# Issuing the first sequence's addition, norm, query product and context keys among the last scan products of a one-core decoder block

## The chip, the cores and the metric

The kernel runs on one core of a Trainium2 chip. The metric is device time in microseconds (us) of one execution; lower is better. Five engines run their own instruction streams in order and meet at semaphores: TensorE (PE), VectorE (DVE), ScalarE (ACT), GpSimd (POOL) and SyncE (SP), which here issues nearly all DMAs.

## What is computed

A decoder block for 16 sequences of 256 tokens with 256 features, each of its three parts followed by a layer norm, cut to what matters:

```python
def mixer(x):                                   # x is also its residual
    xh, gate = split(x @ W_in.T + b_in)         # 512 + 512 features
    xh = silu(causal_conv4(xh) + conv_b)
    u = xh @ W_ssm.T + b_ssm                    # 32 states
    s = scan(lambda h, u: (h @ A.T + u * Bv, h' @ Cv), u)     # one number per token
    y = (s[..., None] * xh + Dv * xh) * silu(gate)
    return y @ W_out.T + b_out + x

x = layernorm(x + mixer(x))
x = layernorm(x + cross_attention(x, context))  # 16 heads of 16
x = layernorm(x + experts(x))                   # 8 experts, top 1, capacity 640
```

## The kernel before, in words

There are three stages, each with one program per engine: `mixer_in` (lines 72 to 527), `attend` (530 to 1394) and `experts` (1397 on).

**mixer_in** works on 8 groups of two sequences. PE projects a group (split into high and low parts), ACT and DVE do the convolution and the gates, POOL multiplies `xh` by the gate into the tile `gated`, and PE turns `xh` into scan inputs (`inject`, lines 226 to 234; ACT copies them to `u`, line 355). The scan is done as products with tables of powers: sums at the ends of 16-token chunks (lines 314 to 317), products within chunks (319 to 323), and products of the chunk ends with lag tables (324 to 329); a transpose (331 to 333) and a DVE copy give `s_rows`, which SP stores to DRAM (lines 180 to 184), so that it can be loaded again as a row broadcast over all partitions (`load_s`, line 645). The scan of the first two sequences alone is done earlier, in the middle of the stage, by `first_ends` and `first_scan`, so that the first sequence's output product (`first_out`, lines 271 to 280) can run before the last `inject`. From it DVE makes the first sequence's residual sum `r1` (line 499), its statistics, and, when POOL has taken the power of the variance (line 207), its normed rows `x1` (lines 517 to 521). In DVE's program those come after the copies of the chunk ends (lines 511 to 516), which wait for PE's products of the last group.

**attend** is a pipeline over sequences. In step n the engines do, for sequence n, keys, queries and their way through DRAM; for n-1, the scores and their row maxima; for n-2, scores again transposed, exponentials and weighing; for n-3 and n-4, output product, norm, router and dispatch; and for n+1, the mixer's output product and norm. Within a step, 16 slots h order the work of each engine. PE's `step` (line 961) begins with `scores(n-1)` in slot 0 and one pair of heads in each even slot; DVE reduces each pair to its maxima (line 1303) before PE may write the next. Between them stand `keys(n)` second half in slot 1, the transposes of `x1` (`turn`, slot 3), `queries` (slot 6), `values(n-1)` (slots 8 and 9), `mixer_out(n+1)` (slots 11 and 12) and `keys(n+1)` first half (slot 15). Keys and queries share one PSUM bank, `ps_d`: ACT adds the bias into `kq` (line 1058), splits off a high part (1067), POOL makes the low part (757), SP stores both to DRAM (`store`, line 674) and loads them back in another layout (`keys_in`, `queries_in`, lines 650 to 672); `scores` waits for those loads. POOL also prepares the residual of the next sequence (`residual`, lines 746 to 753), which DVE adds at line 1335.

At the border of the two stages, PE's attend program waits for the whole scan (`st_ready`, line 813) and for `rstd1`, then makes a set-up product (`setup_pe`, lines 815 to 817), on which DVE's line 1187 and, through `settled`, most of SP's DMAs wait. ACT, DVE and POOL have like waits at lines 1051 to 1054, 1184 to 1186 and 741 to 743. Then come steps -1 and 0, in which there are no scores yet: PE does the keys of sequence 0, `turn`, `queries(0)`, `mixer_out(1)` and the first half of `keys(1)`. The first scores are those of sequence 0, at the start of step 1.

Of the kernel before, what the change touches and what calls it, by code (L numbers as in the profile page):

```python
# [12 lines left out]
F32 = mybir.dt.float32  # L13
# [20 lines left out]
L = 16  # L34
# [37 lines left out]
def mixer_in(nc, block, T, PS, sem, c, dram):  # L72
# [64 lines left out]
    def _(sp):  # L137
# [42 lines left out]
        sp.wait_ge(st_ready, 2)  # L180
        for cq in range(4):
            sp.dma_start(dram["scan"].rearrange("b (q c i) -> q b c i", q=4, c=4)[cq],
                         c["s_rows"][B * cq:B * (cq + 1), :].rearrange("p (c n) -> p c n", c=4)[:, :, 0:L]
                         ).then_inc(c["scan_out"], 16)
# [25 lines left out]
    def _(pe):  # L210
# [101 lines left out]
        pe.wait_ge(u_ready, NG)  # L312
        pe.wait_ge(gate_ready, MH * NG)
        for q in range(Q4):
            mm = pe.matmul(ps_gate[:, 0, 0:NC * B], w_end[:, q].rearrange("p r n -> p (r n)"),
                           u[:, q].rearrange("p c b -> p (c b)"), start=(q == 0), stop=(q == Q4 - 1))
        mm.then_inc(end_mm, 1)

        uc = u[:].rearrange("p q (cq c4) b -> p q c4 cq b", c4=4)
        for c4 in range(4):  # L320
            for q in range(Q4):
                pe.matmul(ps_xh[NS * c4:NS * (c4 + 1), 0, 0:4 * B], w_loc[:, q, :], uc[:, q, c4],
                          start=(q == 0), stop=False, skip_group_check=True)
        pe.wait_ge(ends_ready, 2)
        for lag in range(4):
            mm = pe.matmul(ps_xh[:, 0, lag * B:4 * B], w_lag[:, lag].rearrange("p c n -> p (c n)"),
                           ends[:, 0:4 - lag, :].rearrange("p c b -> p (c b)"),
                           start=False, stop=(lag == 3), skip_group_check=True)
        mm.then_inc(s_mm, 1)

        pe.wait_ge(s_ready, 2)
        pe.transpose(ps_gate[0:4 * B, 0, 0:P], s_all[:].rearrange("p c b -> p (c b)"), c["eye"][:]
                     ).then_inc(st_mm, 1)
# [59 lines left out]
    def _(dve):  # L393
# [117 lines left out]
        dve.wait_ge(end_mm, 2)  # L511
        for c4 in range(4):
            rows = slice(NS * c4, NS * (c4 + 1))
            last = nc.vector.tensor_copy(ends[rows], ps_gate[rows, 0, 0:NC * B].rearrange(
                "p (cq c4 b) -> p c4 cq b", c4=4, b=B)[:, c4])
        last.then_inc(ends_ready, 1)
# [13 lines left out]
def attend(nc, block, T, PS, sem, c, dram):  # L530
# [100 lines left out]
    def _(sp):  # L631
# [49 lines left out]
        sp.wait_ge(c["st_mm"], 2)  # L681
        sp.wait_ge(c["scaled"], 5)
        sp.wait_ge(s["rstd1"], 1)
# [3 lines left out]
        sp.wait_ge(c["scan_out"], 128)  # L687

        def step(n, p):
            first = isinstance(n, int) and n < 0  # L690
            if on(n, -2) and not first:
                load_s(n + 2, p)
# [11 lines left out]
            if on(n, 0):  # L704
# [6 lines left out]
                store(n, p, 1, s["q_split"], q_st)  # L711
                keys_in(n, p, 0)
# [1148 lines left out]
```

## Time and profile before

| | us |
|---|---|
| median of 3 runs | 869.91 (869.25 to 873.31) |
| the profiled execution, its own time | 871.27 |
| its span in the profile | 869.5 |
| TensorE busy, of the span | 800.4 (92%) |
| VectorE busy | 609.1 (70%) |
| ScalarE busy | 400.6 (46%) |
| GpSimd busy | 353.1 (41%) |

The profile splits the span into 40 slices of 21.7 us. `mixer_in` fills about the first six and a half of them, `attend` runs from about 141 us to beyond 600 us, and `experts` fills the rest. The line of PE and the line of its granted clock (PEclk, tenths of full speed) show where TensorE had gaps or ran slower: at the very start, in slices 7 to 9, around the border of attend and experts, and at the end.

```profile
PE   8998987889998999999999999885899999999995
...
PEclk9999998689999999999999999897899999999999
```

Times below are from the start of the span. A busy engine is not always the one that sets the pace: what counts in a stretch is which wait ended last there. In a timeline row, the brackets at its end hold the engine's idle time before it and what ended that. Ends of matmul groups are modelled, so that groups overlap by a few hundredths.

### The profile page before, as it was taken

Reading aid. Unit: us, or ns where it says so; the run is one execution under the profiler, and the core shown is the slowest. Engines: PE = TensorE matmul, PEld = TensorE weight load, DVE = VectorE, ACT = ScalarE, POOL = GpSimd, SP = SyncE. Lnnn points to the kernel's source line nnn. Section 1 sums busy time; section 2 is a strip of 40 time slices with the busy share of each in tenths; the row PEclk is TensorE's granted clock in tenths of the full one; section 3 lists DMA queues with packets and bytes.
Section 4 is the critical chain, followed back from the end, with each engine's and each line's share of the span. In section 5 each row is a group of like instructions: output and inputs, shape, how many; then the busy total and the mean of one; then the engine's idle time right before and its main releaser. Section 6 shows DMA issues by size and latency. Waiting matters only on the chain. (4 is left out here: it accounts for less than half of the span.)

```text
span 869.5 us, 16600 instructions
## 1 busy us (share of the span) xinstructions
PE 800.4 (92%) x5754; PEld 628.8 (72%) x5754; DVE 609.1 (70%) x1456; ACT 400.6 (46%) x644; POOL 353.1 (41%) x292
## 2 busy tenths in 40 slices
PE   8998987889998999999999999885899999999995
PEld 6776765556666767676666666544899999999994
DVE  5889883455788888888888887645266666666754
ACT  5665652135555655555655556452334234423420
POOL 1332442323255444455544453215331454255335
PEclk9999998689999999999999999897899999999999
DMA  4101931454454445465445444131512432343201
GB/s 135 49 27 48 289 106 45 140 152 130 123 169 154 115 148 159 137 172 156 124 135 174 125 143 147 56 116 44 169 51 91 129 120 86 107 146 98 79 1 49
DMA packets 76081, 100.93 MB, mean 116 GB/s; under 512 B 11065, under 2 KB 63522, under 8 KB 76024
## 3 DMA queue, kind: packets, MB, share of 16 engines
q1 hardware_dynamic: 72568, 92.06, 35.2%
q0 software_dynamic: 3456, 8.13, 2.6%
q8 instruction: 33, 0.54, 0.3%
q14 instruction: 24, 0.20, 0.1%
HBM read 65.47 MB, written 35.74 MB: 116 GB/s over the span
## 5 line engine op out<-in xcount | busy, mean ns | idle before, releaser
L1303 DVE TENSOR_REDUCE nmax<-ps_m 128x4 f32<-128x1024 f32 x128 | 156.6, 1224 | 49.7 <-PE ps_m L881 41.8
L1101 ACT ACTIVATE pt<-ps_a 128x1024 f32<-128x1024 f32 x128 | 131.8, 1030 | 76.6 <-PE ps_a L891 51.9
L1576 ACT ACTIVATE hid<-ps_h 128x640 fp32r<-128x640 f32 x64 | 45.2, 706 | 147.1 <-PE ps_h L1504 147.1
L1504 PE MATMUL ps_h<-xt,w_hi 128*128 128x320 f32 x512 | 101.5, 321 | 1.0 <-DVE xt L1591 1.0
L1686 POOL DMA_INDIRECT out_rows<-gated,token x40 | 50.2, 1254 | 91.4 <-issue 91.4
L1641 DVE SCALAR_TENSOR_TENSOR hid<-ps_h,hid 128x640 fp32r<-128x640 f32 x64 | 52.8, 825 | 49.2 <-ACT hid L1576 48.7
L881 PE MATMUL ps_m<-kst,qst 48*128 48x256 f32 x512 | 66.4, 338 | 19.8 <-DVE nmax L1303 15.8
L757 POOL TENSOR_TENSOR half<-kq,half 128x512 fp32r<-128x512 f32 x32 | 41.7, 1302 | 103.2 <-ACT half L1067 103.2
L1504 PEld LDWEIGHTS ps_h<-xt,w_hi 128*128 128x128 f32 x512 | 80.6, 193 | 4.1 <-DVE hid L1641 2.8
L1518 PE MATMUL ps_y<-w,hid 128*128 128x512 f32 x320 | 80.3, 393 | 0.8 <-DVE gated L1659 0.8
L881 PEld LDWEIGHTS ps_m<-kst,qst 48*128 48x128 f32 x512 | 39.6, 191 | 52.8 <-issue 25.8
L194 POOL TENSOR_TENSOR gated<-xh,sgate 128x512 f32<-128x512 f32 x32 | 41.9, 1311 | 87.0 <-ACT xh L350 86.9
L453 DVE SCALAR_TENSOR_TENSOR conv<-ps_xh,taps,conv 128x510 f32<-128x510 f32 (+2 forms) x96 | 71.7, 747 | 3.4
L906 PE MATMUL ps_o<-pt,vals 128*32 128x256 f32 x1024 | 70.5, 394 | 1.1 <-ACT pt L1101 1.1
L1518 PEld LDWEIGHTS ps_y<-w,hid 128*128 128x128 f32 x320 | 57.7, 189 | 11.3 <-DVE gated L1659 1.0
L844 PE MATMUL ps_d<-w_out_sb,y 128*128 128x256 f32 x240 | 60.4, 397 | 1.1 <-ACT kq L1058 1.0
L1504 PE MATMUL ps_h<-xt,w_lo 128*128 128x320 f32 x256 | 59.2, 313 | 0.0
L891 PE MATMUL ps_a<-qst,kst 49*128 49x256 f32 x512 | 53.6, 287 | 2.4 <-ACT pt L1101 2.2
L791 POOL DMA_INDIRECT rows_dram<-pay,dest x32 | 35.1, 1096 | 40.8 <-DVE dest L1269 34.2
L844 PEld LDWEIGHTS ps_d<-w_out_sb,y 128*128 128x128 f32 x240 | 44.8, 196 | 9.4 <-issue 2.2
L1680 POOL TENSOR_TENSOR w<-gated,w 128x2048 fp32r<-128x2048 f32 x8 | 38.9, 4868 | 26.3 <-ACT w L1562 26.1
L1524 PEld LDWEIGHTS ps_y<-w,hid 128*128 128x128 f32 x320 | 43.0, 190 | 4.4 <-DVE hid L1641 1.9
(211 smaller groups left out, 1617.2 us busy)
## 6 DMA issues: line engine op xcount, KB each, us to landing
halves_dram<-half SPq DMA_DIRECT2D x64, 256.0 KB, 2.5
gated<-in_w SPq DMA_DIRECT2D x16, 1024.0 KB, 5.3
kst<-halves_dram SPq DMA_DIRECT2D x64, 128.0 KB, 2.6
qst<-halves_dram SPq DMA_DIRECT2D x64, 128.0 KB, 2.9
rows_dram<-blank SPq DMA_DIRECT2D x1, 5160.0 KB, 21.0
gated<-rows_dram SPq DMA_DIRECT2D x7, 645.0 KB, 4.1
x_raw<-in_x_t SPq DMA_DIRECT2D x8, 512.0 KB, 4.0
xres<-in_x SPq DMA_DIRECT2D x16, 256.0 KB, 4.1
```

Source lines behind the costliest of these rows:

```text
L453: op = nc.vector.scalar_tensor_tensor(out[:, :, late:S], ps[:, :, 0:S - late], taps[:, m, k:k + 1], out[:, :, late:S], ALU.mult, ALU.add)
L844: mm = pe.matmul(ps_d[:, t * D:(t + 1) * D], y[:, m, t * P:(t + 1) * P], w["out"][:, m, :], start=(m == 0), stop=(m == MH - 1), skip_group ...
L881: mm = pe.matmul(ps_m[:, side, t, :], qst[base:base + MR, p, k, t * P:(t + 1) * P], kst[base:base + MR, p, k, :], start=True, stop=True, s ...
L891: mm = pe.matmul(ps_a[:, side, t, :], kst[base:base + MR + 1, p, k, t * P:(t + 1) * P], qst[base:base + MR + 1, p, k, :], start=True, stop ...
L906: mm = pe.matmul(ps_o[VW * i:VW * (i + 1), g, :], vals[:, p, t, h, :], pt[:, h // 2 % 4, h % 2, t, :], start=(t == 0), stop=(t == KT - 1), ...
L1101: nc.scalar.activation(pt[:, k % 4].rearrange("p s t q -> p (s t q)"), ps_a[:].rearrange("p s t q -> p (s t q)"), ACT.Exp).then_inc(s["exp ...
L1303: nc.vector.tensor_reduce(nmax[:, q, :, :, h // 2].rearrange("p t s -> p s t"), ps_m[:], AX.X, ALU.max, negate=True).then_inc(s["max_done" ...
L1504: mm = pe.matmul(ps_h[:, f % 2, c2, 0:HC], w1[a][:, p, k, f * P:(f + 1) * P], xt[:, b, p, k, c2 * HC:(c2 + 1) * HC], start=(n == 0 and k = ...
L1518: pe.matmul(ps_y[:, (p + t) % 2, 0:2 * D], hid[:, HI, f, t * P:(t + 1) * P], w2[:, p, f].rearrange("p a d -> p (a d)"), start=(f == 0), st ...
L1576: nc.scalar.activation(hid[:, HI, f, :].rearrange("p (c n) -> p c n", c=2), ps_h[:, f % 2, :, 0:HC], ACT.Relu).then_inc(s["hid_hi"], 1)
L1641: nc.vector.scalar_tensor_tensor(hid[:, LO, f, :].rearrange("p (c n) -> p c n", c=2), ps_h[:, f % 2, :, 0:HC], 0.0, hid[:, HI, f, :].rearr ...
L1686: nc.gpsimd.indirect_dma_start(out=dram["out"], out_offset=bass.IndirectOffsetOnAxis(ap=token[:, p, t:t + 1], axis=0), in_=new[:, p, t, :] ...
```

## The change

What PE does at the border is put in another order, and the scan's last products become functions that attend's programs call. In `first_step`, PE issues keys of sequence 0, the chunk ends, the products within chunks, the set-up product, `turn` of sequence 0, the lag products, `queries(0)`, the scan's transpose, `mixer_out(1)` and the first half of `keys(1)`. The second half of `keys(1)`, the transposes of `x1` and `queries(1)`, which stood in slots 1, 3 and 6 of step 1 among the scores of sequence 0, now stand ahead of that step's first scores. On DVE the norm of sequence 0 comes ahead of the copies of the chunk ends, and `y` of sequence 1 (line 1321) directly behind them. On SP the store of the scan moves behind the stores of keys and queries of sequence 0, and `load_s(2)` behind `queries_in`; the waits for the whole scan at the head of attend's programs fall away. Two PSUM banks change places. From step 2 on nothing is changed.

```diff
 
     ps_xh = PS("ps_xh", [P, 4, 512], F32)
     ps_gate = PS("ps_gate", [P, 2, 512], F32)
+    ps_set = PS("ps_set", [P, 512], F32)
     ps_u = PS("ps_u", [P, 512], F32)
-    ps_set = PS("ps_set", [P, 512], F32)
...
-        sp.wait_ge(st_ready, 2)
-        for cq in range(4):
...
+        def late_store(sp):
+            sp.wait_ge(st_ready, 2)
...
+        c["late_store"] = late_store
...
-        pe.wait_ge(u_ready, NG)
-        pe.wait_ge(gate_ready, MH * NG)
...
+        def late_ends(pe):
+            pe.wait_ge(u_ready, NG)
...
+            mm.then_inc(end_mm, 1)
+
+        def late_local(pe):
...
+        def late_lags(pe):
+            pe.wait_ge(ends_ready, 2)
...
+        def late_turn(pe):
+            pe.wait_ge(s_ready, 2)
...
-        dve.wait_ge(end_mm, 2)
...
         dve.wait_ge(s["rstd1"], 1)
...
-        dve.wait_ge(s_mm, 2)
-        nc.vector.tensor_copy(s_all[:], ps_xh[:, 0, 0:4 * B].rearrange("p (c b) -> p c b", b=B)).then_inc(s_ready, 1)
-        dve.wait_ge(st_mm, 2)
-        nc.vector.tensor_copy(c["s_rows"][:], ps_gate[0:4 * B, 0, 0:P]).then_inc(st_ready, 1)
-        dve.wait_ge(st_ready, 2)
+
+        def late_ends_out(dve):
...
+        def late_states(dve):
+            dve.wait_ge(s_mm, 2)
...
+        def late_rows(dve):
+            dve.wait_ge(st_mm, 2)
...
+        c["late_ends_out"], c["late_states"], c["late_rows"] = late_ends_out, late_states, late_rows
         dve.wait_ge(gated_done, MH * NG)
...
-    def run(eng, step, end=B + 4):
-
-        for n in range(-1, FIRST):
+    def run(eng, step, end=B + 4, start=-1):
...
-        sp.wait_ge(c["st_mm"], 2)
         sp.wait_ge(c["scaled"], 5)
-        sp.wait_ge(s["rstd1"], 1)
+        sp.wait_ge(s["x1_done"], 1)
+        sp.wait_ge(s["k_mm"], 1)
...
-        sp.wait_ge(c["scan_out"], 128)
-
         def step(n, p):
             first = isinstance(n, int) and n < 0
-            if on(n, -2) and not first:
+            start = isinstance(n, int) and n == 0
+            if on(n, -2) and not first and not start:
                 load_s(n + 2, p)
...
                 store(n, p, 0, s["k_split"], k_st)
                 store(n, p, 1, s["q_split"], q_st)
+                if start:
+                    c["late_store"](sp)
                 keys_in(n, p, 0)
...
             if on(n, 0):
                 queries_in(n, p, 0)
+            if start:
+                sp.wait_ge(c["scan_out"], 128)
+                load_s(2, 0)
...
-        pool.wait_ge(c["st_mm"], 2)
-        pool.wait_ge(c["st_ready"], 2)
...
+        def keep_x1(j):
+            pool.wait_ge(s["x1_done"], j + 1)
...
+            if isinstance(n, int) and n == 0:
+                pool.wait_ge(s["vo_row"], 1)
+                keep_x1(0)
...
-            if on(n, -1):
-                if isinstance(n, int) and n == -1:
-                    pool.wait_ge(s["vo_row"], 1)
-                else:
-                    pool.wait_ge(s["var1_ready"], n + 2)
-                    nc.gpsimd.tensor_tensor(ve1[:], ve1[:], power[:], ALU.pow).then_inc(s["rstd1"], 1)
-                pool.wait_ge(s["x1_done"], n + 2)
-                nc.gpsimd.tensor_tensor(gated[:, 0:KT, bass.ds((n + 1) * S, S)], x1[:],
-                                        c["b_o"][:, None, :].to_broadcast([P, KT, D]), ALU.add
-                                        ).then_inc(s["x1_kept"], 1)
+            if on(n, -1) and not (isinstance(n, int) and n == -1):
+                pool.wait_ge(s["var1_ready"], n + 2)
+                nc.gpsimd.tensor_tensor(ve1[:], ve1[:], power[:], ALU.pow).then_inc(s["rstd1"], 1)
+                keep_x1(n + 1)
...
-        pe.wait_ge(c["st_ready"], 2)
-        pe.wait_ge(s["rstd1"], 1)
-        for k in range(KD):
-            mm = pe.matmul(ps_e[:, 0:D], c["bv_rep"][:, k, :], w["o"][:, k, :], start=(k == 0), stop=(k == KD - 1))
-        mm.then_inc(s["setup_pe"], 1)
...
+        def first_step():
+            keys(0, 0, 0)
+            keys(0, 0, 1)
+            c["late_ends"](pe)
+            c["late_local"](pe)
+            for k in range(KD):
+                mm = pe.matmul(ps_e[:, 0:D], c["bv_rep"][:, k, :], w["o"][:, k, :], start=(k == 0), stop=(k == KD - 1))
+            mm.then_inc(s["setup_pe"], 1)
+            pe.wait_ge(s["k_out"], 1)
+            pe.wait_ge(s["x1_done"], 1)
+            turn(ps_d, x1, s["x1t_mm"])
+            c["late_lags"](pe)
+            pe.wait_ge(c["scaled"], 5)
+            queries(0, 0)
+            queries(0, 1)
+            c["late_turn"](pe)
+            mixer_out(1, 0)
+            mixer_out(1, 1)
+            keys(1, 1, 0)
+
         def step(n, p):
             q = 1 - p
+            second = isinstance(n, int) and n == 1
+            if second:
+                keys(1, 1, 1)
+                pe.wait_ge(s["setup_dve"], 2)
+                pe.wait_ge(s["vo_row"], 1)
+                pe.wait_ge(s["ones_in"], 32)
+                pe.wait_ge(c["st_ready"], 2)
+                pe.wait_ge(s["k_out"], 2)
+                pe.wait_ge(s["x1_done"], 2)
+                turn(ps_d, x1, s["x1t_mm"])
+                queries(1, 0)
+                queries(1, 1)
...
-                if h == 1 and on(n, 0):
+                if h == 1 and on(n, 0) and not second:
                     keys(n, p, 1)
-                if h == 2 and isinstance(n, int) and n == 0:
-                    pe.wait_ge(s["setup_dve"], 2)
-                    pe.wait_ge(c["scaled"], 5)
-                    pe.wait_ge(s["vo_row"], 1)
...
-                if h == 3 and on(n, 0):
+                if h == 3 and on(n, 0) and not second:
...
-                if h == 6 and on(n, 0):
+                if h == 6 and on(n, 0) and not second:
...
-        run(pe, step, B + 1)
+        first_step()
+        run(pe, step, B + 1, 1)
...
-        act.wait_ge(c["st_mm"], 2)
-        act.wait_ge(c["st_ready"], 2)
-        act.wait_ge(s["rstd1"], 1)
...
-        dve.wait_ge(c["scaled"], 5)
-        dve.wait_ge(s["rstd1"], 1)
+        c["late_ends_out"](dve)
+        dve.wait_ge(s_in[1], 16)
+        for m in range(MH):
+            op = nc.vector.scalar_tensor_tensor(y[:, m, :], sb[:, 1], c["d_col"][:, m:m + 1], gated[:, m, S:2 * S],
+                                                ALU.add, ALU.mult)
+        op.then_inc(s["y_done"], 1)
+        c["late_states"](dve)
         dve.wait_ge(s["setup_pe"], 1)
         nc.vector.tensor_tensor(c["b_o"][:], c["b_o"][:], ps_e[:, 0:D], ALU.add).then_inc(s["vo_row"], 1)
...
-                if h == 7 and on(n, -1) and not first:
+                if h == 7 and on(n, -1) and not first and not (isinstance(n, int) and n == 0):
```

## Rows read from the trace of the kernel before

**Rows 1.** Windows view: length, busy us of PE, PEld, DVE, ACT, POOL; PEclk, DMA share, GB/s

```profile
144.00:145.00 1.00, 0.00 (x0) 0.00 (x0) 1.00 (x4) 0.97 (x3) 0.00 (x0) 1.00 0.09 25
...
146.00:147.00 1.00, 0.33 (x3) 0.01 (x1) 0.00 (x0) 0.59 (x1) 0.39 (x1) 0.50 0.71 233
...
300.00:350.00 50.00, 48.30 (x403) 34.98 (x402) 41.32 (x112) 27.78 (x50) 25.25 (x24) 1.00 0.51 154
```

**Rows 2.** Timeline of TensorE at the border; start, duration, engine, line, operation, count

```profile
133.68 1.08 PE L232 MATMUL ps_u<-xh,w_ssm 128*32 128x128 f32 x32
135.25 1.99 PE L315 MATMUL ps_gate<-u,w_end 128*128 128x256 f32 x8 [0.49 <-ACT u L355]
137.18 1.39 PE L322 MATMUL ps_xh<-u,w_loc 128*32 128x64 f32 x32
138.50 1.07 PE L326 MATMUL ps_xh<-ends,w_lag 128*128 128x64 f32 x8
...
140.60 1.10 PE L816 MATMUL ps_e<-w_o_sb,bv_rep_sb 128*128 128x256 f32 x4 [0.42 <-issue]
141.54 1.89 PE L824 MATMUL ps_d<-ctx,w_k_sb 128*128 128x256 f32 x8
145.56 0.75 PE L852 MATMUL ps_d<-eye,x 128*128 128x128 f32 x4 [2.13 <-DMA kst<-ones_r]
146.99 3.78 PE L859 MATMUL ps_d<-x1t,w_q_sb 128*128 128x256 f32 x8 [0.68 <-ACT x1t L1120]
151.79 5.85 PE L844 MATMUL ps_d<-w_out_sb,y 128*128 128x256 f32 x16 [1.02 <-ACT kq L1058]
...
161.03 0.51 PE L881 MATMUL ps_m<-kst,qst 48*128 48x256 f32 x4 [1.41 <-DMA qst<-halves_dram]
```

**Rows 3.** Timeline of TensorE in step 1 and at the start of step 2

```profile
164.88 0.80 PE L881 MATMUL ps_m<-kst,qst 48*128 48x256 f32 x4 [0.24 <-DVE nmax L1303]
167.00 0.80 PE L881 MATMUL ps_m<-kst,qst 48*128 48x256 f32 x4 [1.32 <-DVE nmax L1303]
167.73 3.78 PE L859 MATMUL ps_d<-x1t,w_q_sb 128*128 128x256 f32 x8
171.44 0.79 PE L881 MATMUL ps_m<-kst,qst 48*128 48x256 f32 x4
172.44 3.78 PE L833 MATMUL ps_d<-w_v_sb,ctx 128*128 128x256 f32 x8 [0.21 <-ACT kq L1058]
...
176.94 1.97 PE L844 MATMUL ps_d<-w_out_sb,y 128*128 128x256 f32 x8
...
184.60 0.50 PE L881 MATMUL ps_m<-kst,qst 48*128 48x256 f32 x4 [1.37 <-DVE nmax L1303]
```

**Rows 4.** Timeline of ScalarE: copy of the turned x1, and query bias of sequence 0

```profile
146.35 0.59 ACT L1120 COPY x1t<-ps_d 128x512 f32<-128x512 f32 x1 [1.31 <-PE ps_d L852]
150.81 0.84 ACT L1058 ACTIVATE kq<-ps_d,bq 128x256 f32<-128x256 f32 x2 [3.87 <-PE ps_d L859]
```

**Rows 5.** Timeline of VectorE at the border

```profile
133.79 0.69 DVE L499 TENSOR_TENSOR r<-ps,x2b 128x512 f32<-128x512 f32 x1 [3.14 <-PE ps L277]
...
137.28 0.92 DVE L514 COPY ends<-ps_gate 32x64 f32<-32x64 f32 x4 [1.53 <-PE ps_gate L315]
...
157.69 0.69 DVE L1335 TENSOR_TENSOR r<-ps_d,x2b 128x512 f32<-128x512 f32 x1 [12.43 <-PE ps_d L844]
...
160.55 0.73 DVE L1347 TENSOR_SCALAR x<-r,mv,ve 128x256 f32<-128x256 f32 x2 [0.83 <-POOL ve L800]
```

**Rows 6.** Timeline of GpSimd: end of the residual of sequence 1

```profile
154.95 1.26 POOL L753 TENSOR_TENSOR x2b<-x2b,xres 128x512 f32<-128x512 f32 x1
```

**Rows 7.** Timeline of SyncE's DMA issues: store of the scan, queries of sequence 0

```profile
140.53 1.75 SPq L182 DMA_DIRECT2D scan_dram<-s_rows  x4
...
153.67 0.87 SPq L678 DMA_DIRECT2D halves_dram<-half  x2
...
156.58 1.75 SPq L671 DMA_DIRECT2D qst<-halves_dram  x4
```

More of the change, by code:

```diff
@@ L324, in _ @@
[L324 to L333, printed above, removed]
+        def late_ends(pe):
+            pe.wait_ge(u_ready, NG)
+            pe.wait_ge(gate_ready, MH * NG)
+            for q in range(Q4):
+                mm = pe.matmul(ps_gate[:, 0, 0:NC * B], w_end[:, q].rearrange("p r n -> p (r n)"),
+                               u[:, q].rearrange("p c b -> p (c b)"), start=(q == 0), stop=(q == Q4 - 1))
+            mm.then_inc(end_mm, 1)
@@ new lines, in late_local @@
+        def late_local(pe):
+            uc = u[:].rearrange("p q (cq c4) b -> p q c4 cq b", c4=4)
+            for c4 in range(4):
+                for q in range(Q4):
+                    pe.matmul(ps_xh[NS * c4:NS * (c4 + 1), 0, 0:4 * B], w_loc[:, q, :], uc[:, q, c4],
+                              start=(q == 0), stop=False, skip_group_check=True)
+        def late_lags(pe):
+            pe.wait_ge(ends_ready, 2)
+            for lag in range(4):
+                mm = pe.matmul(ps_xh[:, 0, lag * B:4 * B], w_lag[:, lag].rearrange("p c n -> p (c n)"),
+                               ends[:, 0:4 - lag, :].rearrange("p c b -> p (c b)"),
+                               start=False, stop=(lag == 3), skip_group_check=True)
+            mm.then_inc(s_mm, 1)
@@ L510, in _ @@
         nc.vector.tensor_scalar(c["ve1"][:], c["mv1"][:, :, 1], EPS, None, ALU.add).then_inc(s["var1_ready"], 1)
-        dve.wait_ge(end_mm, 2)
[L512 to L516, printed above, removed]
         dve.wait_ge(s["rstd1"], 1)
@@ L521, in _ @@
         op.then_inc(s["x1_done"], 1)
-        dve.wait_ge(s_mm, 2)
-        nc.vector.tensor_copy(s_all[:], ps_xh[:, 0, 0:4 * B].rearrange("p (c b) -> p c b", b=B)).then_inc(s_ready, 1)
-        dve.wait_ge(st_mm, 2)
-        nc.vector.tensor_copy(c["s_rows"][:], ps_gate[0:4 * B, 0, 0:P]).then_inc(st_ready, 1)
-        dve.wait_ge(st_ready, 2)
+        def late_ends_out(dve):
+            dve.wait_ge(end_mm, 2)
+            for c4 in range(4):
+                rows = slice(NS * c4, NS * (c4 + 1))
+                last = nc.vector.tensor_copy(ends[rows], ps_gate[rows, 0, 0:NC * B].rearrange(
+                    "p (cq c4 b) -> p c4 cq b", c4=4, b=B)[:, c4])
+            last.then_inc(ends_ready, 1)
+        def late_states(dve):
+            dve.wait_ge(s_mm, 2)
+            nc.vector.tensor_copy(s_all[:], ps_xh[:, 0, 0:4 * B].rearrange("p (c b) -> p c b", b=B)).then_inc(s_ready, 1)
+        def late_rows(dve):
+            dve.wait_ge(st_mm, 2)
+            nc.vector.tensor_copy(c["s_rows"][:], ps_gate[0:4 * B, 0, 0:P]).then_inc(st_ready, 1)
+        c["late_ends_out"], c["late_states"], c["late_rows"] = late_ends_out, late_states, late_rows
         dve.wait_ge(gated_done, MH * NG)
@@ L593, in attend @@
     FIRST, LAST = 6, B - 3
-    def run(eng, step, end=B + 4):
-        for n in range(-1, FIRST):
+    def run(eng, step, end=B + 4, start=-1):
+        for n in range(start, FIRST):
             step(n, n % 2)
```

23 lines of the change are left out of this document (11 added, 12 removed).

## The prediction

> **What bounds the kernel now.** I read the busy lines of the page first: TensorE is busy for 92% of the span, and in the steady steps nearly always (48.30 of 50 us [rows 1]). There, time that is gained ahead of a step stays gained: no later transfer or engine is shown waiting for a fixed moment. The border of the two stages is the opposite, so I went to the windows and then to the timelines. There PE stands still for whole microseconds (0.00 busy in 144 to 145), while the first keys go through ScalarE, and right after it the granted clock falls to 0.50, the lower of its two levels, 1.2 GHz [rows 1]. The reader should see in the timeline of TensorE that from the last `inject` (133.68, 1.08 us, so to 134.76) to the first scores (161.03) each piece waits for one on another engine. Among them are two groups that run at the lower clock: `queries(0)` takes 3.78 us, and `mixer_out(1)`, half of it slow, 5.85 us; eight like products take 1.97 to 1.99 us at full clock [rows 2, 3]. The first scores are released last by the load of the queries [rows 2]. From there, step 1 takes 184.60 - 161.03 = 23.57 us [rows 2, 3], much of it at the lower clock: four score products take 0.80 us instead of 0.50 [rows 3].
>
> **Part 1: from the last inject to mixer_out(1).** The same PE instructions run in another order; none is added. Keys of sequence 0 need `r1`, which ends at 133.79 + 0.69 = 134.48 [rows 5], so they start at 134.76, with the bank free. Then follow, with the durations of their rows, keys 1.89, chunk ends 1.99, products within chunks 1.39, set-up 1.10, `turn` 0.75, lag products 1.07 [rows 2] and queries 1.97 at full clock (by the eight products of [rows 3]; PE would have no idle time before them). The sum is 10.16; neighbouring groups overlap by about 0.1 in the rows, six times, so 9.6: queries end at 144.3. The covers: `turn` begins at about 140.7 and needs `x1` and the key bias. DVE no longer stops for the chunk ends in between, and from the residual sum to the end of `x1` sequence 1 took 160.55 + 0.73 - 157.69 = 3.59 [rows 5], so `x1` is there at 137.4; the bias, 0.84 [rows 4] behind keys, at 137.5. The copies of the chunk ends (0.92 [rows 5]) end at 139.5 and lag products start at 141.4. The copy of the turned `x1` (0.59 [rows 4]) lies beside the lag products (1.07). The scan's transpose lies beside the query bias. If one of these covers fails, its own duration, below 1 us, comes on top. Behind queries come the bias, 0.04 + 0.84, and 0.14 to PE (150.81 + 0.84 to 151.79 [rows 2, 4]): `mixer_out(1)` starts at 145.3 instead of 151.79, 6.5 us earlier. PE then has had one gap of a microsecond, no more, so I take its 16 products at full clock, 2 x 1.97 = 3.9 instead of 5.85. It ends at 149.2.
>
> **What is late next.** The residual sum of sequence 1 also needs POOL's `x2b`. From the query bias to its end it took 154.95 + 1.26 - 150.81 = 5.40 [rows 4, 6]; from 144.35 that gives 149.75. So the sum starts at 149.8, held back by 0.5, and 7.9 us earlier than at 157.69. The load for it is issued behind the set-up product, about 141, before the point where the kernel now issues its late loads, and has 6 us. POOL's `keep_x1` moves from ahead of the key split to behind it; it ends before the query split can begin.
>
> **Part 2: from the residual sum to the first scores.** Keys of sequence 1 start at 149.8 + 0.69 + about 0.1 = 150.6 and end at 152.5. The bias ends at 153.4, and so does `x1` (149.8 + 3.59). `turn` (0.75), copy (0.04 + 0.59) and a handshake bring `queries(1)` to 154.95; now they stand ahead of the scores, not among them. At full clock they end at 156.9, at half clock (3.78) at 158.7. In this stretch PE has some 3 us of work in 5.7 us, spread over three gaps. In the profile such a stretch is what stood ahead of the fall at 146 [rows 1], so I take half clock here.
>
> **The other path to these scores is SP's queue.** The store of the query halves followed the query bias by 153.67 - 150.81 = 2.86, and from that store to the first scores it took 161.03 - 153.67 = 7.36 [rows 2, 4, 7], with `keys_in` and `queries_in` (1.75 for four) in it. Now the scan's four stores, 1.75 [rows 7], come between: 144.35 + 2.86 + 7.36 + 1.85 = 156.4. Moved behind `queries_in` are the wait for those stores and `load_s(2)`; what is queued behind them is the second half of keys and queries, needed in the fifth pair of scores, 8 us later. The lower bound of this store's cost is nothing (156.4 lies under 156.9), the upper bound its 1.75, if PE came in at full clock and the loads landed late. I take nothing. So the first scores come at 158.7 instead of 161.03: **2.3 us** gained (4.1 at full clock).
>
> **Part 3: step 1.** Taking `queries(1)` out of it saves 4.44 - 2.12 = 2.3 (the pair with queries behind it, 167.00 to 171.44, against the pair without, 164.88 to 167.00), and the wait of `values` for the query bias, 0.21 [rows 3]. Keys and `turn` stood beside DVE's reductions there and save nothing. The rest of the step I leave at its present speed, half clock included: **2.5 us**. From step 2 on the programs are the same, so I count nothing.
>
> **The sum.** 2.3 + 2.5 = 4.8 us. The profiled execution took 871.27 (span 869.5); 4.8 less is 866.5. The median of the runs is 1.36 under that execution, so the prediction is 869.91 - 4.8 = 865.1. A measurement of this kernel can tell about 0.5%, 4.35 us, from no change; the limit is 865.6, and my forecast lies close to it.
>
> **The clock, by row and by rule.** The rows show it at 0.50 behind gaps, and show the price, 3.78 against 1.97 for eight products. In the Trainium skill, TensorE: Matmul & The Clock Gate, section "Part 1: The HAM clock gate", the throttled state is the default and only activity lifts it; it adds that the gate does not start with the kernel, so that the place of a rise differs from run to run. By that rule the thinned-out scores of step 1 speak against this change: the half clock of step 1 could last through more of its products, which is the third case below. One profiled execution cannot show that spread.
>
> **The rivals.**
> - *Full clock.* It stays up from 134.76 on, as the dense order of PE's work would have it. Then the first scores come at 156.9 (4.1), and step 1 gains 2.5, 1.8 in `values` and 4 x 0.3 in the scores: about 9.6, or 860.3. Against it: the gaps of part 2, and a step that begins with four pairs of scores alone.
> - *Given back in step 1.* The gains of 2.3 and 2.5 come, but the stretch that lifted the clock by 176.94 now lacks its queries, and the two `mixer_out(2)` groups run at 3.78 instead of 1.97: 3.6 back, 1.2 left, 868.7. For it: before, the lift came only after `queries(1)` and `values` in a row [rows 3].
> - *Slower: PE at half clock from `mixer_out(1)` on, in front of scores it now blocks.* In its new place PE must go through keys, `turn` and queries of sequence 1 before the first scores. At half clock: `mixer_out` 7.56 from 145.3 to 152.9, sum and handshake 0.8, keys 3.78 to 157.5, bias 0.9, `turn` some 1.2, copy 0.7, queries 3.78: 164.1. That is 3.1 later than 161.03; 2.5 comes back in step 1, 3.6 goes on `mixer_out(2)` and some 0.9 on the keys behind it: 5.1 slower, 875.0. It decides once the first scores come later than 163.5. Against it: the gap ahead of `mixer_out(1)` is 1 us, where those that lowered the clock were above 2 us [rows 2].
> - *The change does less than it says*, because the loads hold the scores: by part 2 at most 1.75 of the gain; that lies inside the range.
>
> **How the numbers follow.** The forecast has 0.52, full clock 0.20, given back 0.22, slower 0.06. The forecast's own spread, some 2 us for covers and for where the clock rises, straddles 865.6: 0.31 of it falls on the faster side. Faster: 0.31 + 0.20 = 0.51. Within 0.5%: 0.21 + 0.22 = 0.43. Slower: 0.06. The range goes from 861.0, nearly the full-clock case, to 869.3, just above the given-back case; the slower case and the edge of the full-clock case are left out.
>
> **What would show it.** Right: `mixer_out(1)` near 145.3 and about 3.9 long; the residual sum near 149.8; first scores between 156.9 and 158.7, released by PE's own queries and not by a load; the fourth and fifth pair of scores of step 1 about 2.1 apart instead of 4.44; step 2's first scores near 179.8; the rest shifted by that. Wrong: `queries(0)` or `mixer_out(1)` at 3.78 for eight, scores waiting for the queries' load, or step 1 longer than 21.1.

## The result and the profile after

The changed kernel took 865.44 us (median of 10 runs, 862.83 to 869.91), the kernel before on the same chip 869.64 (10 runs, 867.79 to 876.35). The ratio is 0.9939, with a 95% interval of 0.9915 to 0.9963: 0.6% faster, 4.20 us by the medians. The forecast was 865.1, in a range from 861.0 to 869.3. The profiled execution of the changed kernel took 867.87, its span is 866.1.

The timeline of TensorE in the changed kernel, from the last `inject` to step 2, is the counterpart of [rows 2, 3]:

```profile
135.57 1.08 PE L235 MATMUL ps_u<-xh,w_ssm 128*32 128x128 f32 x32
136.58 1.99 PE L841 MATMUL ps_d<-ctx,w_k_sb 128*128 128x256 f32 x8
...
143.89 1.96 PE L876 MATMUL ps_d<-x1t,w_q_sb 128*128 128x256 f32 x8
...
146.88 3.69 PE L861 MATMUL ps_d<-w_out_sb,y 128*128 128x256 f32 x16 [0.91 <-ACT kq L1100]
152.82 1.97 PE L841 MATMUL ps_d<-ctx,w_k_sb 128*128 128x256 f32 x8 [2.25 <-DVE r L1383]
155.92 0.63 PE L869 MATMUL ps_d<-eye,x 128*128 128x128 f32 x4 [1.13 <-ACT kq L1100]
157.22 3.38 PE L876 MATMUL ps_d<-x1t,w_q_sb 128*128 128x256 f32 x8 [0.68 <-ACT x1t L1162]
160.53 0.74 PE L898 MATMUL ps_m<-kst,qst 48*128 48x256 f32 x4
...
168.72 0.80 PE L898 MATMUL ps_m<-kst,qst 48*128 48x256 f32 x4 [1.42 <-DVE nmax L1351]
169.44 3.78 PE L850 MATMUL ps_d<-w_v_sb,ctx 128*128 128x256 f32 x8
...
173.94 2.35 PE L861 MATMUL ps_d<-w_out_sb,y 128*128 128x256 f32 x8
...
182.00 0.50 PE L898 MATMUL ps_m<-kst,qst 48*128 48x256 f32 x4 [1.37 <-DVE nmax L1351]
```

From `inject` to the end of `queries(0)` PE has no idle time any more. Then come the gaps in the brackets, 0.91, 2.25, 1.13 and 0.68, and the scores stand directly behind `queries(1)`. The windows of the changed kernel (length, then busy us and instructions of PE, PEld, DVE, ACT and POOL, granted clock, DMA share and GB/s) are the counterpart of [rows 1]:

```profile
144.00:145.00 1.00, 1.00 (x5) 0.90 (x6) 0.51 (x2) 0.00 (x0) 0.41 (x1) 1.00 0.61 207
151.00:152.00 1.00, 0.00 (x0) 0.00 (x0) 0.01 (x1) 0.00 (x0) 0.85 (x1) 1.00 0.89 265
158.00:159.00 1.00, 1.00 (x4) 0.82 (x3) 0.00 (x0) 0.00 (x0) 0.17 (x1) 0.50 0.68 188
```

The microsecond that was empty is full, at full clock; the stop has moved to 151, and by 158, behind this gap and the next two, the clock is at 0.50 (1.2 GHz).

In this execution the last `inject` came 1.89 us later than before (135.57 against 133.68). Apart from the places of two PSUM banks, nothing that the change touches lies ahead of it, and one and the same kernel has it at 131.21 and 133.57 in two executions (e8 and e10 below). So the table, and every time below with a plus sign, counts from the start of the last `inject` row of the same execution. "Tail" is from the last scores of the attend stage to the first product of the experts (`ps_h`), "experts" from there to the end of the span.

| | mixer_out(1) | first scores | step 2's first scores | step 1 takes | last scores | tail | experts | time |
|---|---|---|---|---|---|---|---|---|
| before | +18.11 | +27.35 | +50.92 | 23.57 | +430.22 | 57.35 | 248.2 | 871.27 |
| after | +11.31 | +24.96 | +46.43 | 21.47 | +423.19 | 61.59 | 245.8 | 867.87 |

The border gives 4.49: 2.39 at the first scores and 2.10 in step 1. The lead then grows to 7.03 by the last scores, through steps whose programs are the same. The start takes 1.89 back, and tail and experts together 1.84 (61.59 + 245.8 against 57.35 + 248.2): 7.03 - 1.89 - 1.84 = 3.3, where the spans differ by 3.4. The first of these numbers is the change. The experiments ask which part of it makes the 4.49, and whether the others belong to it.

### The profile page after: what moved, and what is told of

It is laid out like the page before. It is cut to its first block and busy times, and to the rows that moved or that the text cites. A ratio compares the mean times of both kernels' runs of the same rounds, so it can differ in the third digit from the quotient of the medians.

```text
span 866.1 us, 16595 instructions
## 1 busy us (share of the span) xinstructions
PE 799.9 (92%) x5754; PEld 629.0 (73%) x5754; DVE 606.6 (70%) x1456; ACT 400.7 (46%) x644; POOL 352.8 (41%) x292
## 5 line engine op out<-in xcount | busy, mean ns | idle before, releaser
L1552 PE MATMUL ps_h<-xt,w_hi 128*128 128x320 f32 x512 | 99.5, 316 | 1.0 <-DVE xt L1639 1.0
L1552 PEld LDWEIGHTS ps_h<-xt,w_hi 128*128 128x128 f32 x512 | 78.6, 188 | 4.2 <-DVE hid L1689 2.7
L1566 PEld LDWEIGHTS ps_y<-w,hid 128*128 128x128 f32 x320 | 57.7, 189 | 11.3 <-DVE gated L1707 0.9
L861 PE MATMUL ps_d<-w_out_sb,y 128*128 128x256 f32 x240 | 58.6, 388 | 1.0 <-ACT kq L1100 0.9
L923 PEld LDWEIGHTS ps_o<-pt,vals 128*32 128x32 f32 x1024 | 27.4, 112 | 26.1 <-issue 10.5
```

Of the source, the lines that this page charges most:

```text
L861: mm = pe.matmul(ps_d[:, t * D:(t + 1) * D], y[:, m, t * P:(t + 1) * P], w["out"][:, m, :], start=(m == 0), stop=(m == MH - 1), skip_group ...
L923: mm = pe.matmul(ps_o[VW * i:VW * (i + 1), g, :], vals[:, p, t, h, :], pt[:, h // 2 % 4, h % 2, t, :], start=(t == 0), stop=(t == KT - 1), ...
L1552: mm = pe.matmul(ps_h[:, f % 2, c2, 0:HC], w1[a][:, p, k, f * P:(f + 1) * P], xt[:, b, p, k, c2 * HC:(c2 + 1) * HC], start=(n == 0 and k = ...
L1566: pe.matmul(ps_y[:, (p + t) % 2, 0:2 * D], hid[:, HI, f, t * P:(t + 1) * P], w2[:, p, f].rearrange("p a d -> p (a d)"), start=(f == 0), st ...
```

## The experiments

Each was run once with a profile; e9, e10 and e12 were also timed in five rounds against the kernel before. Beside e1 to e4 the kernel before took 870.07 in one run, beside e5 to e8 876.63, so their single times (e1 864.82, e2 872.93, e3 871.53, e4 863.26, e5 868.73, e6 863.53) are not compared with it; the marks are. How far a mark moves by itself is seen in e8 and e10, one kernel in two executions: 0.48 at the first scores, 0.59 at step 2. A difference of that size in one execution decides nothing. In the diffs, "-" and "+" are against the changed kernel unless another is named.

**e1, the changed order without clearing step 1.** The second half of keys, `turn` and queries of sequence 1 go back into slots 1, 3 and 6 of step 1.

```diff
-                keys(1, 1, 1)
...
-                pe.wait_ge(s["k_out"], 2)
-                pe.wait_ge(s["x1_done"], 2)
-                turn(ps_d, x1, s["x1t_mm"])
-                queries(1, 0)
-                queries(1, 1)
...
-                if h == 6 and on(n, 0) and not second:
+                if h == 6 and on(n, 0):
...
```

> The changed kernel with keys (second half), turn and queries of sequence 1 put back among the scores of step 1; all else as changed. Marks are counted from the start of the last inject; kernel before: first scores +27.35, step 2 +50.92; changed: +24.96, +46.43. Theory A (the prediction's two terms: an earlier border, and 2.5 us from clearing step 1): the first scores no longer wait for queries of sequence 1 and come when the loads have landed, about +22.9, and step 1 takes its 23.5 us again, so step 2 at about +46.5: what clearing step 1 saves it pays for ahead of the scores. Rival B (clearing step 1 is what gains): the loads are no earlier than about +24.5 and step 2 comes at +48 or later.

The first scores came at +22.87, step 2 at +47.41, so step 1 took 24.54; the execution took 864.82. TensorE's timeline in e1 (its last `inject` at 131.63):

```profile
154.50 0.80 PE L898 MATMUL ps_m<-kst,qst 48*128 48x256 f32 x4 [4.52 <-DMA qst<-halves_dram]
...
162.19 3.78 PE L876 MATMUL ps_d<-x1t,w_q_sb 128*128 128x256 f32 x8
```

With PE out of the way, the loads release the scores (first row), 2.1 us earlier than in the changed kernel. That is the price of standing ahead of them. Against that, `queries(1)` at half clock is back in the step (second row): clearing step 1 shortens it by 24.54 - 21.47 = 3.07, and 0.98 is left. That lies between the two expectations (+46.5 and +48), and little above the 0.59 that one kernel moves; 0.40 of it is `queries(1)`, at 3.38 in the changed kernel and 3.78 here. The time of this run, 3.05 below that of the changed kernel's profile, doesn't speak against that: its `inject` came 3.94 earlier (131.63), and its tail and experts took 57.44 and 248.1.

**e2, clearing step 1 alone.** The kernel before, with the same five calls ahead of the first scores of step 1.

```diff
+            if second:
+                keys(1, 1, 1)
+                pe.wait_ge(s["k_out"], 2)
+                pe.wait_ge(s["x1_done"], 2)
+                turn(ps_d, x1, s["x1t_mm"])
+                queries(1, 0)
+                queries(1, 1)
...
```

> The kernel before with this part of the change alone: keys (second half), turn and queries of sequence 1 ahead of the first scores of step 1. Theory A: with the old border the residual sum of sequence 1 comes at +24.0, its queries start 5.2 us later and end at +31 to +33, so first scores at +31 to +33, step 1 at 21.5 us, step 2 at +52.7 to +54.5: 2 to 3.5 us slower than before. Rival B (clearing step 1 is what gains): step 2 at +48.8.

First scores at +30.99, step 2 at +51.49, 0.57 later than before. That is better than I expected (+52.7 at the least). The clock is the likely reason: here `queries(1)` took 1.99; with the 3.78 of [rows 3] in its place, step 2 would by this estimate have come 1.8 later, at +53.3. A loss of 0.57 is no more than one kernel moves. What the run does show is that on the old border this part alone gains nothing, since it delays the first scores by 3.64 and shortens the step by 3.07.

**e3, the rest of the change with PE's old order.** The scan's products stand before keys and queries of sequence 0 again; DVE, SP, POOL and the cleared step 1 stay changed.

```diff
         def first_step():
-            keys(0, 0, 0)
-            keys(0, 0, 1)
             c["late_ends"](pe)
             c["late_local"](pe)
+            c["late_lags"](pe)
+            c["late_turn"](pe)
...
+            keys(0, 0, 0)
+            keys(0, 0, 1)
...
```

> The changed kernel with TensorE's old order at the border: chunk ends, products within chunks, lag products, the scan's transpose and the set-up product first, then keys, turn and queries of sequence 0, then mixer_out(1); the programs of the other engines as changed. Theory A (TensorE's order is what makes the border shorter, because its gaps are filled): mixer_out(1) at +15 to +17 instead of +11.31, first scores 3.9 to 5.7 us later, at +28.9 to +30.7, step 2 at +50 to +52. Rival C (the waits removed from the other engines and from SP's queue are what gains): mixer_out(1) and first scores within 0.7 us of the changed kernel's.

The border in the timeline of TensorE in e3:

```profile
134.86 1.08 PE L235 MATMUL ps_u<-xh,w_ssm 128*32 128x128 f32 x32
...
141.49 0.30 PE L340 MATMUL ps_gate<-eye,s_all 128*64 128x128 f32 x1 [0.72 <-DVE s_all L537]
...
145.37 0.66 PE L869 MATMUL ps_d<-eye,x 128*128 128x128 f32 x4 [0.99 <-ACT kq L1100]
146.79 3.12 PE L876 MATMUL ps_d<-x1t,w_q_sb 128*128 128x256 f32 x8 [0.77 <-ACT x1t L1162]
150.93 5.34 PE L861 MATMUL ps_d<-w_out_sb,y 128*128 128x256 f32 x16 [1.02 <-ACT kq L1100]
```

Gaps and half clock are back: `queries(0)` and `mixer_out(1)` take 3.12 + 5.34 = 8.46, against 1.96 + 3.69 = 5.65 in the changed kernel. `mixer_out(1)` starts at +16.07, the first scores come at +28.95, step 2 at +50.14. So 50.14 - 46.43 = 3.7 of the 4.49 hang on PE's order and 0.8 on the rest, which is little above the 0.59; the theory that the moved waits of the other engines do it falls. Up to 0.4 of the 3.7 may belong to VectorE's changed order, which puts `y` ahead of the copy of `s_all`: PE's wait for that copy is 0.72 here and was 0.32 before.

**e4, the clock held up.** Idle products that nobody reads fill PE's gaps: 8 behind `mixer_out(1)`, 4 behind keys, 2 behind `turn`, 4 in each of slots 1, 3, 5 and 7 of step 1.

```diff
+        def fill(n):
+            for _ in range(n):
+                pe.matmul(ps_o[:, 2, :], c["bv_rep"][:, 0, :], w["o"][:, 0, :], start=True, stop=True, skip_group_check=True)
...
```

> The changed kernel with products added that nobody reads, in TensorE's gaps: eight behind mixer_out(1), four behind the second half of keys(1), two behind turn, four behind each of the first four pairs of scores. Theory A with its half-clock term (the lower clock costs about 1.4 us in queries(1) and 1.8 in values, and some 0.3 in every pair of scores): granted clock 1.00 from 134 us on, first scores at +23.5, step 2 at +42.6 to +43.5. Rival D (the clock is not what sets these stretches, waits for other engines are): first scores within 0.5 us of +24.96 and step 2 within 1 us of +46.43, although the clock stays up.

From `inject` to step 2 all of it ran at full clock (1.00), yet the first scores came at +24.94 as the rival had them, and step 2 at +45.18, between the two expectations. The fill had been sized wrongly. The timeline of TensorE in e4 shows two records for each idle product, so that eight of them take 3.62 us, 0.45 each, where I had counted 0.25:

```profile
148.15 3.62 PE L980 MATMUL ps_o<-w_o_sb,bv_rep_sb 128*128 128x256 f32 x16
151.60 1.89 PE L841 MATMUL ps_d<-ctx,w_k_sb 128*128 128x256 f32 x8
```

Keys of sequence 1 had to wait for the fill, and in step 1 the pairs stood 2.36 apart instead of 1.83. As a measure of the clock this run is spoilt.

**e5, half the fill** (4, 2, 1 and 2 per slot).

> As the fill before (idle products in TensorE's gaps), but with half as many, since one of them took 0.45 us and not the 0.25 reckoned: four behind mixer_out(1), two behind the second half of keys(1), one behind turn, two behind each of the first four pairs of scores, so that they fit into the gaps. Theory A (the half-clock term): queries(1) start at about +21.7 as in the changed kernel and take 1.97 instead of 3.38, first scores at +23.5; pairs 1.83 apart, values at 1.97 instead of 3.78; step 2 at +41.6 to +42.5 instead of +46.43. Rival D (clock not what sets it): first scores within 0.5 of +24.96, step 2 within 1 us of +46.43 with the clock at 1.00.

First scores at +24.88, step 2 at +47.57, later than the changed kernel. Two things hide the clock here. ScalarE's split of `queries(0)` waited 1.92 for the store of the key halves (0.60 in the changed kernel), so the residual came later. And the step, with pairs 1.83 apart at first, stopped for one of 5.59. The timelines of VectorE, GpSimd and TensorE in e5 show it:

```profile
165.59 4.62 DVE L1378 SCALAR_TENSOR_TENSOR y<-sb,d_col_sb,gated 128x256 f32<-128x256 f32 x4
170.14 1.21 DVE L1360 TENSOR_REDUCE nmax<-ps_m 128x4 f32<-128x1024 f32 x1
...
165.45 1.27 POOL L776 TENSOR_TENSOR half<-kq,half 128x512 fp32r<-128x512 f32 x1 [8.01 <-ACT half L1118]
166.68 1.45 POOL L770 TENSOR_TENSOR x2b<-xres,b_out_sb 128x512 f32<-128x512 f32 x1
168.21 1.33 POOL L772 TENSOR_TENSOR x2b<-x2b,xres 128x512 f32<-128x512 f32 x1
...
171.41 0.50 PE L898 MATMUL ps_m<-kst,qst 48*128 48x256 f32 x4 [3.16 <-DVE nmax L1360]
171.84 3.18 PE L861 MATMUL ps_d<-w_out_sb,y 128*128 128x256 f32 x8
```

VectorE's four products for `y` of sequence 2 took 4.62, exactly while GpSimd split queries and added the residual; the reduction and the next scores stood behind them, and in PE's gap the clock fell again (`mixer_out(2)` 3.18).

**e11, e5 with GpSimd's residual of sequence 2 held back until `y` of sequence 2 is done**, to tell whether it was that neighbour.

```diff
+                if isinstance(n, int) and n == 1:
+                    pool.wait_ge(s["y_done"], 3)
                 residual(n + 1, q)
```

> The kernel of e5 (clock kept up in step 1) with one wait more: POOL makes the residual of sequence 2 only when DVE has made y of sequence 2. In e5 those four products of DVE took 4.62 us beside POOL's three operations (1.66 alone, in the kernel before). Theory G (DVE and POOL slow each other when both run on SBUF): y takes 1.7 to 3 us, the pair of scores behind it comes 2.6 to 4 us after the one ahead instead of 5.59, step 1 takes 20 to 21 us instead of 22.69. Rival H (the slow y comes from something else, the loads in flight or the wait for its scan row): y stays above 4 us.

VectorE and GpSimd in e11:

```profile
165.09 2.68 DVE L1380 SCALAR_TENSOR_TENSOR y<-sb,d_col_sb,gated 128x256 f32<-128x256 f32 x4
...
165.25 1.44 POOL L776 TENSOR_TENSOR half<-kq,half 128x512 fp32r<-128x512 f32 x1 [8.32 <-ACT half L1120]
167.85 1.26 POOL L770 TENSOR_TENSOR x2b<-xres,b_out_sb 128x512 f32<-128x512 f32 x1 [1.15 <-DVE y L1380]
```

`y` fell from 4.62 to 2.68 with one GpSimd operation beside it instead of three, and the long pair to 3.64. The first scores came at +23.42, step 2 at +42.59. As far as one execution can, this run measures the clock: against the changed kernel 1.54 at the first scores (0.16 of it from a residual sum at +16.26 instead of +16.42) and another 2.30 in step 1 (19.17 against 21.47).

**e6, the changed kernel with the residual of sequence 1 early.** SP loads `x` of sequence 1 ahead of the ones rows, and GpSimd adds the residual before it keeps `x1` and splits the queries.

```diff
+        sp.wait_ge(s["x_added"], 1)
+        sp.dma_start(xres[:], dram["x"][S:2 * S, :]...).then_inc(x_in[1], 16)
...
+                residual(1, 1)
                 pool.wait_ge(s["vo_row"], 1)
                 keep_x1(0)
```

> The changed kernel with the residual of sequence 1 prepared earlier: SP issues the load of its x ahead of the ones rows and without waiting for the set-up product, and POOL makes the two sums ahead of keep_x1 instead of behind the query split. Theory A (after the change POOL's residual is what is late behind mixer_out(1)): the residual sum starts at +15.1 when mixer_out(1) ends, not at +16.42; first scores 1.3 us earlier, +23.6, step 2 at +45.0. Rival E (the queries' way through DRAM or TensorE's own work is late next): residual sum earlier, but first scores and step 2 within 0.4 us of +24.96 and +46.43.

In e6 the sum follows the products with no other wait (VectorE, TensorE):

```profile
148.81 0.69 DVE L1386 TENSOR_TENSOR r<-ps_d,x2b 128x512 f32<-128x512 f32 x1 [3.43 <-PE ps_d L864]
...
156.44 0.50 PE L901 MATMUL ps_m<-kst,qst 48*128 48x256 f32 x4 [0.41 <-DMA qst<-halves_dram]
```

It came at +15.24 (changed kernel +16.42), the first scores at +22.87, now released by the load, and step 2 at +43.75, better than expected: with the shorter gaps ahead of it `queries(1)` still ran at full clock (1.99), and the two first pairs stood 1.82 and 1.83 apart. The edit does a second thing: SP stores the key halves before the set-up product, so that ScalarE's split of the queries no longer waits for that store (0.60 in the changed kernel). The numbers hold both.

**e7, e1 with the scan's store ahead of the query store; e8, e7 with e6's edit; e9, the changed kernel with both edits; e10, e8's kernel again, timed; e12, e9 with a fill of 2, 2, 1 and 2 and with e11's wait.** The store's edit:

```diff
+                if start:
+                    c["late_store"](sp)
                 store(n, p, 1, s["q_split"], q_st)
-                if start:
-                    c["late_store"](sp)
```

> The kernel of e1 (nothing of sequence 1 ahead of the first scores) with SP's four stores of the scan ahead of the stores of the queries instead of behind them. Theory A (in e1 the loads of keys and queries hold the first scores, and the scan's stores in SP's queue hold the loads): first scores 1.9 us earlier than in e1, at +21.0, step 2 at +45.5. Rival F (the stores in the queue cost nothing, the wait is for landing): first scores within 0.4 us of e1's +22.87.

> The kernel of e7 with the residual of sequence 1 prepared earlier as in e6, which also lets SP store the keys before the set-up product. Theory A: the high part of the queries no longer waits 0.6 us for that store, so loads and first scores at +20.4, step 2 at +44.9. Rival: no change from e7, +21.0 and +45.5.

> The changed kernel, its clearing of step 1 kept, with the residual of sequence 1 early (as in e6) and the scan's stores ahead of the queries' (as in e7). In e6 the first scores came at +22.87, released by a load, with queries(1) ended at +22.46. Theory A: with the loads 1.9 us earlier the scores come at +22.4, step 2 at about +43.3, so the time lies 3 us under the changed kernel's, 0.4 us from that of the next run. Rival: TensorE at half clock in queries(1) and in the scores takes it back, step 2 at +45 or later.

> The kernel of e8 (border as changed, step 1 as before, scan's stores and residual early), now timed in five rounds. Theory A: by its marks (step 4 at +91.92 against +93.48 in the changed kernel and +99.66 before) 7.7 us under the kernel before and 1.6 us under the changed one: ratio 0.991 to the kernel before. Rival: the marks at the border are lost again behind, ratio above 0.994.

> The kernel of e9 (residual of sequence 1 and the scan's stores early, step 1 cleared) with e5's idle products in TensorE's gaps (two behind mixer_out(1), two behind keys, one behind turn, two behind each of the first four pairs) and with e11's wait of POOL's next residual for y. Theory: first scores at about +22.3 as in e9, step 1 at 19.2 us as in e11, step 2 at +41.5; another 1.6 us under e9, ratio to the kernel before about 0.988. Rival: what is gained at the border is lost again where attend ends, as in the changed kernel's profiled execution: ratio no lower than e9's 0.9903.

| | mixer_out(1) | first scores | step 2's first scores | step 1 takes | last scores | tail | experts | time or ratio to before |
|---|---|---|---|---|---|---|---|---|
| e7 | +11.31 | +21.72 | +44.50 | 22.78 | +423.38 | 57.38 | 246.9 | 864.15 |
| e8 | +11.30 | +20.74 | +43.52 | 22.78 | +422.26 | 57.11 | 246.9 | 859.3 |
| e9 | +11.31 | +22.39 | +43.16 | 20.77 | +418.42 | 59.37 | 247.0 | 0.9903 (0.9867 to 0.9939) |
| e10 | +11.31 | +21.22 | +44.11 | 22.89 | +420.56 | 61.49 | 245.6 | 0.9895 (0.9862 to 0.9929) |
| e11 | +11.30 | +23.42 | +42.59 | 19.17 | +420.91 | 61.47 | 245.7 | 864.45 |
| e12 | +11.30 | +22.38 | +40.88 | 18.50 | +420.61 | 61.48 | 245.5 | 0.9870 (0.9836 to 0.9904) |

By e7 against e1, the scores come 1.15 earlier without the four stores of the scan in front of the loads that release them; 0.22 of it is a shorter wait of ScalarE for the store of the key halves (0.37 against 0.59). With both edits step 2 comes 3.9 earlier than in e1 (e8) and 3.3 earlier than in the changed kernel (e9). Of the 3.9, 1.76 lie in step 1 itself, where `values` ran at full clock (1.99 against 3.75). What is late next is a load again: in e7, e8 and e10 keys of sequence 2 wait 0.66 to 1.44 for their context. With and without the cleared step 1 (e9, e10) the measured ratios can't be told apart. e12 is the fastest: 860.38 us against 871.36, and its interval lies below that of the changed kernel's ratio; by 0.9870 / 0.9939 it is 0.7% faster than that. Its interval and e9's overlap, so what the fill and the wait add to e9 is not shown by the times; at step 2 it is 2.3.

## Why the prediction was right, and where it was lucky

The sum was 2.3 + 2.5 = 4.8. The marks give 2.39 + 2.10 = 4.49 at step 2, and the medians, over ten runs each, 4.20.

**Part 1 held.** `mixer_out(1)` was forecast 145.3 - 133.68 = +11.6 and 3.9 long; it was +11.31 and 3.69, at full clock, behind `queries(0)` at 1.96. All covers held.

**What is late next: right in its place, wrong in its size.** The residual sum was said to be held back by 0.5 by GpSimd's `x2b`. It was held back by 1.42. VectorE, GpSimd and ScalarE in the changed kernel:

```profile
151.99 0.69 DVE L1383 TENSOR_TENSOR r<-ps_d,x2b 128x512 f32<-128x512 f32 x1 [4.61 <-POOL x2b L772]
...
150.59 1.26 POOL L772 TENSOR_TENSOR x2b<-x2b,xres 128x512 f32<-128x512 f32 x1
...
147.33 0.62 ACT L1109 CAST half<-kq 128x512 fp32r<-128x512 f32 x1 [0.60 <-DMA halves_dram<-half]
```

Of the 0.9 between the two, 0.5 is that the products ended earlier than forecast (+15.0 against +15.5). For the rest the missing term is the 0.60 in the last row: ScalarE may not overwrite `half` before the key halves are stored, and this store, which I did not follow past SP's queue, is issued at 143.15, behind the load of `x` (142.72), which waits for the set-up product. Over the runs that leave this order alone the wait was 0.37 (e7) to 1.92 (e5). The forecast of +16.1 for the sum still came out near the +16.42: from the query bias to the end of `x2b` it took 150.59 + 1.26 - 145.89 = 5.96 instead of 5.40, but the bias started 0.35 earlier than forecast (+10.32 against +10.67).

**Part 2 held.** `queries(1)` was taken at half clock, 3.78, and took 3.38; the scores were forecast 25.0 behind `inject` and came at +24.96, released by PE's own queries. The other path was put at 156.4, +22.7, and e1 shows it at +22.87. That the scan's store costs nothing in the changed kernel holds; without PE in front it costs 0.9 to 1.15 (e7), inside the bounds that were given.

**Part 3 gave the right number under the wrong heading.** Step 1 was forecast at 21.1 and took 21.47. A step longer than 21.1 was named as a sign of being wrong; it came up, by 0.4, because 2.10 was gained there and not 2.5. The 2.5 also stood in the sum as if clearing the step were worth that. The same move puts PE in front of the scores: e1 has them 2.1 earlier without it. Its net worth is 1.0 on the new border (e1), 0.4 to 1.0 with both edits (e9 against e8 and e10), hardly more than one kernel moves, and nothing on the old border (e2). The sum came out right because part 2 had counted the delay; what it hid is that nearly the whole gain is that of PE's order at the border (e3: 3.7 of 4.49).

**From step 2 on, nothing.** Step 2 took 22.56 against 23.79 before, and the lead grew by another 1.3 up to the last scores. The same programs took between 375.3 (e9) and 380.0 us (e3) from step 2's first scores to the last ones, 379.30 before and 376.76 after. One kernel alone took 378.74 (e8) and 376.45 (e10). So the difference is within the scatter, no effect of the change is shown there, and the zero stands.

**The tail is scatter too.** Over the 14 profiles the tail took 57.1 to 57.5 (before, e1, e3, e4, e6, e7, e8), 61.5 to 61.6 (after, e2, e5, e10, e11, e12), or 59.4 (e9). One and the same kernel has both, e8 57.11 and e10 61.49. Where the tail is long, experts then take 245.5 to 245.8, otherwise 246.9 to 248.3. The last output product of attend, in the kernel before, the changed kernel, e8 and e10:

```profile
595.45 1.99 PE L926 MATMUL ps_d<-w_o_sb,ont 128*128 128x256 f32 x8 [0.68 <-ACT ont L1096]
592.85 3.78 PE L943 MATMUL ps_d<-w_o_sb,ont 128*128 128x256 f32 x8 [0.68 <-ACT ont L1138]
585.11 1.99 PE L946 MATMUL ps_d<-w_o_sb,ont 128*128 128x256 f32 x8 [0.68 <-ACT ont L1135]
588.18 3.78 PE L946 MATMUL ps_d<-w_o_sb,ont 128*128 128x256 f32 x8 [0.67 <-ACT ont L1135]
```

It takes 3.78 in all six long tails and 1.99 in the other eight. From e8 to e10 the tail grows by 4.38: 2.41 up to the start of this product, through groups at half clock, and 1.79 in it. So the clock makes the long tail; what makes it rise late or fall early there was not tried. By the Trainium skill, TensorE: Matmul & The Clock Gate, section "Part 1: The HAM clock gate", the gate doesn't start with the kernel, so the place of a rise differs between runs; the two runs of one kernel agree with that: behind the last scores, products are back at full clock after 16.6 us in e8 and after 22.2 in e10. One profile therefore can't rate a change of 4 us from its span.

**The rivals.** Full clock did not come by itself; where it was brought about (e11), it was worth 3.8 at step 2, not the 4.8 between the forecast and that rival, since at full clock `y` sets the long pair (3.64), which the forecast of that rival had not seen. "Given back in step 1" did not come: the clock rose while `mixer_out(2)` ran (2.35, then 1.99 for eight). The slower case did not come: the gap of 0.91 ahead of `mixer_out(1)` left the clock up. But the reason given against it, that the gaps which lowered the clock were above 2 us, does not hold in the rows: in the kernel before, the clock falls once more between the scores at 161.03 (0.51) and those at 164.88 (0.80) [rows 2, 3], with no gap above 1.41 since `mixer_out(1)`, and in e9 it falls among the scores of step 1 (0.50, then 0.79) with no gap above 1.33 since its `mixer_out(1)`.

## What to carry to other kernels

Where an engine stops several times between two stages, put the products that are ready into the gaps of a chain of dependent ones; here that was worth 3.7 us (e3), and in two groups of products alone full clock took 2.8 off (5.65 against 8.46). Work that is hoisted out of a step is worth the step's gain less the delay of what it is now in front of: follow the other path to that point, and count both. Then follow the next wait to its end through every buffer that must come free, and judge by marks close to the change, not by the span of one execution, once a kernel that is run twice has shown how far its marks move by themselves.

## What was not expected of the hardware

How long VectorE's four `y` products take depends on what GpSimd does beside them; both of their tiles lie in SBUF. In step 1 they took 1.66 or 1.67 us in the six profiles where no GpSimd operation ran beside them (before, e1, e2, e7, e8, e10), and 2.02 to 4.62 in the eight where one did. In the kernel before, GpSimd stood idle from 165.46 to 173.11. Since the change brings `queries(1)` forward, GpSimd's split of it and the residual of sequence 2 now run into `y`: 2.68 in the changed kernel, hidden there by `values` at half clock (3.78), 2.68 beside one GpSimd operation (e11), 4.62 beside three (e5). VectorE's reductions, which read PSUM, stay at 1.23. VectorE in the kernel before, then VectorE and GpSimd in the changed kernel, where the reduction and GpSimd's first addition run from 167.3 to 168.6 together and the second addition runs beside `y`:

```profile
168.98 1.66 DVE L1321 SCALAR_TENSOR_TENSOR y<-sb,d_col_sb,gated 128x256 f32<-128x256 f32 x4
```

```profile
167.34 1.23 DVE L1351 TENSOR_REDUCE nmax<-ps_m 128x4 f32<-128x1024 f32 x1 [0.89 <-PE ps_m L898]
168.48 2.68 DVE L1369 SCALAR_TENSOR_TENSOR y<-sb,d_col_sb,gated 128x256 f32<-128x256 f32 x4
...
167.36 1.25 POOL L770 TENSOR_TENSOR x2b<-xres,b_out_sb 128x512 f32<-128x512 f32 x1
168.70 1.39 POOL L772 TENSOR_TENSOR x2b<-x2b,xres 128x512 f32<-128x512 f32 x1
```

The Trainium skill, SBUF — State Buffer, section "SBUF: two separate sides", says that a VectorE operation with two SBUF inputs and a GpSimd operation that reads SBUF take a shared pair of ports in turn, each for its whole instruction. e11 agrees with it: `y` grew by 1.02 and the split beside it by 0.18 (1.44 against 1.26), together 1.20, nearly the 1.26 that the split takes alone. In e5 three operations, 3.8 us if each ran alone, made `y` only 2.96 longer. The ports themselves no run here shows.
